# A transformer layer with routed experts on one core: loops written out, two rows for -max, transposed normalisation, and phase 1 reordered

### Which function is being tuned?

```python
xn = layernorm(x)                                  # x: 8 x 1024 x 256, fp32
# causal attention, 16 heads of 16
q, k, v = split(xn @ w_qkv)
scores = where(causal, q @ k.T / sqrt(256), -1e30)
attn = softmax(scores) @ v @ w_o
# routed experts: E = 8, top 2, capacity 1024, hidden 1024
logits = relu(xn @ rw1 + rb1) @ rw2 + rb2
vals, ids = top_k(logits, 2)
probs = softmax(vals)
pos = cumsum(one_hot(ids)) - 1                     # over all tokens
disp[ids, pos] += xn * (pos < 1024)
eo = relu(disp @ ew1 + eb1) @ ew2 + eb2
y = sum over the 2 choices of eo[ids, pos] * probs * (pos < 1024)
out = x + attn + y
```

### What does the change do?

All hardware loops become loops of the generating program, so that each engine's instructions stand once for every block and unit, and the loads and statistics of blocks that do not exist are left out. In phase 1 the counts of block n are computed behind the second router tile of block n + 1 (`places`), VectorE's work for them moves behind the next block's normalisation (`positions`), and all eight hidden tiles go to ScalarE. In phase 2 the negated maxima are two bf16 rows, not three, made by two operations instead of five; the attention output is transposed out of PSUM, multiplied by the reciprocal of its sums while transposed, and transposed back, and TensorE may write the bank again after the first transpose.

The diff, cut to its core (`choice`, `weights` and `positions` hold the operations of before, in the same order; of VectorE's old loop only its order is shown):

```diff
+MROWS = 2
...
-        GA, GD = 6, 8
+        ACT_M, DVE_M = (0, 1, 2, 3, 4, 5, 6, 7), ()
+        GA, GD = len(ACT_M) + 2, len(DVE_M) + 4
 
         def g_end(g):
 
             if g < 8:
-                return ("A", g // 2) if g % 2 == 0 else ("D", g // 2)
-            return ("A", 4 + g - 8) if g < 10 else ("D", 4 + g - 10)
+                return ("A", ACT_M.index(g)) if g in ACT_M else ("D", DVE_M.index(g))
+            return ("A", len(ACT_M) + g - 8) if g < 10 else ("D", len(DVE_M) + g - 10)
...
-            with pool.Fori(0, 2 * B // PB) as i:
+            for i in range(NB // PB):
                 for p in range(PB):
                     n = PB * i + p
-                    inverse_deviation(n + 2)
+                    if n + 2 < NB:
+                        inverse_deviation(n + 2)
...
-            with act.Fori(0, 2 * B // PB) as i:
+            for i in range(NB // PB):
                 for p in range(PB):
                     n = PB * i + p
-                    for m in range(0, 8, 2):
+                    for m in ACT_M:
                         act.wait_ge(g_ready, 14 * n + m + 1)
                         nc.scalar.activation(hT[:, m, :], ringG[(14 * p + m) % 4][:, :], ACT.Relu,
                                              bias=biasT[:, RB + m:RB + m + 1]).then_inc(g_act, 1)
-                    for c in range(KC):
-                        high(c, n + 1, (p + 1) % 2)
+                    if n + 1 < NB:
+                        for c in range(KC):
+                            high(c, n + 1, (p + 1) % 2)
...
-            with act.Fori(0, B) as b:
+            for b in range(B):
...
+            def rest(n, k):
+
+                dve.wait_ge(b1_done, 4 * n + k + 1)
+                dve.wait_ge(split_done, 4 * n + k + 1)
+                nc.vector.tensor_tensor(res[k][:, :], ringG[(14 * n + 10 + k) % 4][:, :],
+                                        qst[k][:, 0, :], ALU.subtract).then_inc(g_dve, 1)
...
+            def choice(n):
+
+                dve.wait_ge(s_ready, n + 1)
...
+                        rest(n, 1)
...
+                                        ).then_inc(m_ready, 1)
+                nc.vector.tensor_tensor(one["gap"][:, :], one["top1"][:, :], one["top0"][:, :], ALU.subtract
+                                        ).then_inc(gap_ready, 1)
...
-            with dve.Fori(0, 2 * B // PB) as i:
...
-                    hidden(1)
-                    hidden(3)
-                    q, times = later(i, p, 1, PB)
-                    normalize(n + 1, (p + 1) % 2, q, 16 + 128 * times)
-                    hidden(5)
-                    hidden(7)
-                        low(c, n + 1, (p + 1) % 2)
...
-                    rest(0)
...
-                    rest(2)
-                    rest(3)
...
-                    dve.wait_ge(p_ready, n + 1)
...
+            for n in range(NB):
+                if n:
+                    rest(n - 1, 2)
+                    rest(n - 1, 3)
+                    weights(n - 1)
+                if n + 1 < NB:
+                    q, times = (n + 1) % PB, (n + 1) // PB
+                    normalize(n + 1, (n + 1) % 2, q, 16 + 128 * times)
+                if n:
+                    positions(n - 1)
+                if n + 1 < NB:
                     for c in range(KC):
+                        low(c, n + 1, (n + 1) % 2)
+                if n + 2 < NB:
+                    statistics(n + 2, n % 2, n // 2 + 2)
+                dve.wait_ge(l_ready, n + 1)
+                nc.vector.tensor_copy(ltp[:, :], bL[:, :]).then_inc(lt_done, 1)
+                rest(n, 0)
+                choice(n)
+            rest(NB - 1, 2)
+            rest(NB - 1, 3)
+            weights(NB - 1)
+            positions(NB - 1)
...
-                dve.wait_ge(m_rows[h], 48 * (u + 1))
-                nc.vector.tensor_scalar(mparts[h][:, 0, :], bAV[0][0:16, 0:P], -1.0, None, ALU.mult)
-                nc.vector.tensor_scalar(nm[:, :], bAV[0][0:16, 0:P], -1.0, None, ALU.mult).then_inc(mn_ready, 1)
-                dve.wait_ge(mn_ready, M + 1)
-                nc.vector.tensor_tensor(nmr[:, :], nm[:, :], mparts[h][:, 0, :], ALU.subtract).then_inc(mp_step, 1)
-                dve.wait_ge(mp_step, 2 * M + 1)
-                nc.vector.tensor_copy(mparts[h][:, 1, :], nmr[:, :]).then_inc(mp_step, 1)
-                dve.wait_ge(mp_step, 2 * M + 2)
-                nc.vector.tensor_tensor(mparts[h][:, 2, :], nmr[:, :], mparts[h][:, 1, :], ALU.subtract
-                                        ).then_inc(mp_ready, 1)
+                dve.wait_ge(m_rows[h], 16 * MROWS * (u + 1))
+                top = bAV[0][0:16, 0:P]
+                nc.vector.tensor_scalar(mparts[h][:, 0, :], top, -1.0, None, ALU.mult).then_inc(mp_step, 1)
+                dve.wait_ge(mp_step, M + 1)
+                nc.vector.scalar_tensor_tensor(mparts[h][:, 1, :], top, -1.0, mparts[h][:, 0, :], ALU.mult, ALU.subtract
+                                               ).then_inc(mp_ready, 1)
...
-                D = 3 * (2 * u + c)
+                D = 3 * (2 * u + c) + 3
+                cells = den[:, :].rearrange("p (n r) -> p n r", r=32)
                 if stage == 0:
                     dve.wait_ge(av_done, 2 + NS * u + (4 if c == 0 else 12))
                     dve.wait_ge(att_done, 2 * u + c + 2)
                     nc.vector.transpose(den[:, :], bAV[c][:, :]).then_inc(den_ready, 1)
                 if stage == 1:
                     dve.wait_ge(den_ready, D + 1)
-                    nc.vector.reciprocal(rsum[:, :], den[:, :].rearrange("p (n r) -> p n r", r=32)[:, :, DH]
-                                         ).then_inc(den_ready, 1)
+                    nc.vector.reciprocal(rsum[:, :], cells[:, :, DH]).then_inc(den_ready, 1)
                 if stage == 2:
                     dve.wait_ge(den_ready, D + 2)
-                    nc.vector.transpose(rden[:, :].rearrange("p (n r) -> p n r", r=32),
-                                        rsum[:, :].rearrange("p (n a) -> p n a", a=1).to_broadcast([P, 16, 32])
-                                        ).then_inc(den_ready, 1)
+                    nc.vector.tensor_tensor(cells[:, :, 0:DH], cells[:, :, 0:DH],
+                                            rsum[:, :].rearrange("p (n a) -> p n a", a=1).to_broadcast([P, 16, DH]),
+                                            ALU.mult).then_inc(den_ready, 1)
                 if stage == 3:
                     dve.wait_ge(den_ready, D + 3)
                     dve.wait_ge(att_moved[c], 64 + 64 * u)
-                    nc.vector.tensor_tensor(att[c][:, :], bAV[c][:, :], rden[:, :], ALU.mult
-                                            ).then_inc(att_done, 1)
+                    nc.vector.transpose(att[c][:, :], den[:, :]).then_inc(att_done, 1)
...
+            def places(n):
+
+                pe.wait_ge(m_ready, n + 1)
+                pos = bR[:, 64:64 + TB * E]
+                for t in range(TB):
+                    d = pos[:, E * t:E * (t + 1)]
+                    mm(d, before[:, :], m8[:, t, :], start=True, stop=False)
+                    for tt in range(t):
+                        mm(d, onesb[:, :], m8[:, tt, :], start=False, stop=False)
+                    o = mm(d, onesb[:, :], carry[:, :], start=False, stop=True)
+                o.then_inc(p_ready, 1)
...
-            with pe.Fori(0, 2 * B // PB) as i:
+            for i in range(NB // PB):
...
+                        if m == 1 and n:
+                            places(n - 1)
+                    if n + 1 < NB:
+                        transposes(n + 1, (p + 1) % PB)
...
-                    pe.wait_ge(m_ready, n + 1)
-                    pos = bR[:, 64:64 + TB * E]
-                    for t in range(TB):
-                        d = pos[:, E * t:E * (t + 1)]
-                        mm(d, before[:, :], m8[:, t, :], start=True, stop=False)
-                        for tt in range(t):
-                            mm(d, onesb[:, :], m8[:, tt, :], start=False, stop=False)
-                        o = mm(d, onesb[:, :], carry[:, :], start=False, stop=True)
-                    o.then_inc(p_ready, 1)
+            places(NB - 1)
...
-                o = mm(bank[:, 0:nq], ks[g][0:KR + PARTS, kt // 4, j, P * (kt % 4):P * (kt % 4 + 1)],
-                       qs[g][0:KR + PARTS, c, j, q0 - 512 * c:512],
+                o = mm(bank[:, 0:nq], ks[g][0:KR + MROWS, kt // 4, j, P * (kt % 4):P * (kt % 4 + 1)],
+                       qs[g][0:KR + MROWS, c, j, q0 - 512 * c:512],
...
-                        pe.wait_ge(mn_ready, 2 * u + 2)
+                        pe.wait_ge(mp_ready, 1 + 2 * u + 2)
                     else:
-                        pe.wait_ge(att_done, 2 * u + 2)
+                        pe.wait_ge(den_ready, 6 * u + 1)
...
-                    if k[0] == "M":
-
-                        pe.wait_ge(att_done, 2 * u + (3 if k == "M0" else 1))
-                        if k == "M1":
-                            pe.wait_ge(mn_ready, 2 * u + 1)
+                    if k == "M1":
```

(130 more changed lines are left out.)

### What did one profiled run look like?

The page is one execution under the profiler, slowest core; times in us unless marked ns, Lnnn a source line. Parts: engine busy times, 40 slices in busy tenths (PEclk is TensorE's granted clock), DMA queues, the critical chain, the costliest instruction groups (busy, mean ns, idle before and its releaser), DMA issues. The chain is left out here.

```text
span 1965.6 us, 47438 instructions
## 1 busy us (share of the span) xinstructions
PE 1807.6 (92%) x12174; PEld 1145.7 (58%) x12174; DVE 1498.4 (76%) x4416; ACT 1128.7 (57%) x2373; POOL 839.4 (43%) x836
## 2 busy tenths in 40 slices
PE   5988989897799999999998999899899989989995
PEld 4766767675355556655655555566555556645653
DVE  4766666577788868878886888788688878878883
ACT  2333333233276756667776666677676756657772
POOL 4544545444543343334435344444443444334433
PEclk9999989898699989999999999999899999999997
DMA  9553544346546345343554544454546345444653
GB/s 302 172 172 118 161 139 139 117 148 169 112 69 116 62 91 92 71 82 68 112 90 86 94 72 86 70 104 77 93 67 114 58 86 96 80 87 68 109 90 54
DMA packets 165845, 205.95 MB, mean 105 GB/s; under 512 B 29307, under 2 KB 139523, under 8 KB 165456
## 3 DMA queue, kind: packets, MB, share of 16 engines
q1 hardware_dynamic: 140272, 180.00, 40.2%
q0 software_dynamic: 25312, 22.90, 7.5%
HBM read 119.89 MB, written 94.96 MB: 109 GB/s over the span
## 5 line engine op out<-in xcount | busy, mean ns | idle before, releaser
L860 ACT ACTIVATE pt<-bank 128x512 f32<-128x512 f32 (+3 forms) x1536 | 747.6, 493 | 441.8 <-PE bank L1358 410.0
L1121 DVE CUSTOM_DVE_ANT_0 bank<-bank,causal 128x128 f32<-128x128 f32 (+3 forms) x1056 | 517.7, 497 | 194.5 <-PE bank L1347 166.9
L1347 PE MATMUL bank<-ks,qs 96*128 96x512 bf16 (+3 forms) x1584 | 531.8, 336 | 36.6 <-DVE mxA L1121 14.3
L1358 PE MATMUL bank<-qs,ks 99*128 99x512 bf16 (+3 forms) x1536 | 524.9, 342 | 36.3 <-issue 23.5
L1124 DVE TENSOR_REDUCE mxB<-bank 128x1 f32<-128x512 f32 x528 | 349.5, 685 | 38.3 <-PE bank L1347 33.8
L1358 PEld LDWEIGHTS bank<-qs,ks 99*128 99x128 bf16 x1536 | 149.9, 98 | 334.1 <-ACT pt L860 240.1
L687 POOL TENSOR_SCALAR_AFFINE_SELECT pt<-pt 128x512 f32<-128x512 f32 x256 | 166.8, 651 | 386.8 <-ACT pt L860 386.4
L1379 PE MATMUL bank<-pt,vh 128*32 128x512 f32 (+3 forms) x3072 | 327.3, 498 | 0.1
L1347 PEld LDWEIGHTS bank<-ks,qs 96*128 96x128 bf16 x1584 | 157.2, 99 | 101.4 <-DVE mxB L1121 34.8
L710 POOL TENSOR_TENSOR hl<-hf,hh 128x512 fp32r<-128x512 f32 x128 | 162.7, 1277 | 35.0 <-ACT hh L901 35.0
L1249 PE MATMUL bank<-w2l,hh 128*128 128x256 f32 x512 | 173.4, 339 | 0.0
(11 more groups left out here) (162 smaller groups left out, 3396.6 us busy)
## 6 DMA issues: line engine op xcount, KB each, us to landing
ks<-qk_parts SPq DMA_DIRECT2D x204, 128.0 KB, 4.1
qs<-qk_parts SPq DMA_DIRECT2D x204, 128.0 KB, 6.4
qk_parts<-qst SPq DMA_DIRECT2D x64, 384.0 KB, 2.6
wstage<-in_L_ffn_ew_dram SPq DMA_DIRECT2D x18, 1024.0 KB, 6.2
vh<-v_ones SPq DMA_DIRECT2D x33, 512.0 KB, 3.5
v_ones<-vst SPq DMA_DIRECT2D x64, 256.0 KB, 3.0
xb<-in_L_attn_x_dram SPq DMA_DIRECT2D x18, 512.0 KB, 4.1
out_dram<-wob POOLq DMA_DIRECT2D x36, 256.0 KB, 4.6
```

Of the source, the lines that this page charges most:

```text
L860: nc.scalar.activation(pt[s % 2][:, j, 0:nq], bS2[j % 2][:, 0:nq], ACT.Exp, scale=RS).then_inc(exp_done, 1)
L1121: nc.vector.tensor_tensor_reduce(bank, bank, causal[:, 512 - nk:512], 1.0, LOWEST, ALU.add, ALU.max, accum_out=dst).then_inc(s1_max, 1)
L1347: o = mm(bank[:, 0:nk], qs[g][0:KR, qt // 4, j, P * (qt % 4):P * (qt % 4 + 1)], ks[g][0:KR, kc, j, 0:nk], start=True, stop=True)
L1358: o = mm(bank[:, 0:nq], ks[g][0:KR + PARTS, kt // 4, j, P * (kt % 4):P * (kt % 4 + 1)], qs[g][0:KR + PARTS, c, j, q0 - 512 * c:512], start ...
```

### How long did it take before?

| | before |
|---|---|
| median of 3 runs | 1965.79 us (1965.77 to 1968.31) |
| profiled execution, its own time | 1967.17 us |
| span in the profile | 1965.6 us |
| mean granted TensorE clock | 0.952 |
| TensorE matmul busy | 1807.6 us (92%) |
| VectorE busy | 1498.4 us (76%) |
| ScalarE busy | 1128.7 us (57%) |
| GpSimd busy | 839.4 us (43%) |

### Faster or slower?

New time over old: 0.9328, so faster.

The changed kernel takes 1834.83 us (median of 4 runs, 1834.43 to 1835.39), against 1967.05 us for the kernel before beside it (1965.77 to 1968.47). The ratio is 0.9328, 95% interval 0.9312 to 0.9344: 132 us less, and the two profiled spans differ by the same, 1965.6 - 1833.6 = 132.0 us.

A forecast was written before the change was run, and what follows sets the result against it. TensorE, over 90% busy, was taken to set the pace where the change acts in phase 1, VectorE not the main limit. Gains of 25 + 30 + 11 + 24 + 15 + 10 = 115 us lead from 1966 to 1850 us, range 1815 to 1892.

The forecast's parts named there:

- The waits for the choice: Phase 1, block ends: 15 of TensorE's 16 waits for VectorE's expert choice, 1.7 us each, should go: 25 us.
- The clock of phase 1: Phase 1: mean granted clock 0.91 loses 39 us in some 430; 30 us of it expected back.
- Jumps back in phase 1: Phase 1: written-out loops remove three waits of TensorE for VectorE, 11.4 us, counted as 11.
- Jumps back in phase 2 and the clock behind them: Phase 2: TensorE's seven waits at the jump back, 23.5 us, go; about 15 us of lost clock return.
- Less work for VectorE in phase 2: Phase 2: dropped -max steps, shorter normalisation multiply and earlier PSUM bank release; only 10 us counted, VectorE not main limit.
- Hidden tiles on ScalarE: Phase 1: four more hidden tiles per block on ScalarE, idle for over 60%, cost nothing on the path.
- The strongest rival, starved instruction fetch in straight-line code: Whole kernel: longer code starves several engines' fetch more than ten jumps did; with ring waits about 1985 us; slower 0.03.
- The other half of this rival: Phase 1, third router tile: late residual subtractions make new ring waits; part of the same 1985 us case, slower 0.03.

### Why was the prediction right, and which terms were off?

The main cause of the measured gain is that TensorE, which sets the pace of both phases, no longer stops for long: neither at the jumps back of the hardware loops nor for the top-2 choice at the end of each block of phase 1. Each stop cost its own time and then some microseconds at the lower clock. The kernel before with its loops alone written out took 1901.9 us, 63.8 us less in its two phases; the changed kernel with only the count matmuls (tokens per expert) put back to the end of their own block took 1882.8 us, against 1834.8 us, and its phase 1 was 45.6 us longer. Together that is 109.4 of the 132 us. The runs of the kernel before lie up to 10 us apart, so the first figure is uncertain by some microseconds.

- **The waits for the choice, forecast 25 us.** Right: with the counts back at the end of the block TensorE waited 25.8 us in 15 blocks.
- **The clock of phase 1, forecast 30 us.** Right in cause and nearly in size. TensorE's busy time in phase 1 fell by 31.8 us for almost the same products, while the mean clock rose from 0.91 to 0.98. With the counts put back phase 1 lost 19.8 us beyond the recorded waits; with seven products per block that nobody reads in the wait's place, and a gap as long as before, it was 17.7 us shorter again, which is the clock almost alone. With the loops alone written out phase 1 fell by 18.5 us, 11.4 of it waits, which leaves about 7.1 us for the clock behind the three jumps. These parts sum to some 25 to 27 us; the 5 to 7 us up to 31.8 were not resolved.
- **Jumps back in phase 1, forecast 11 us.** Right: the three waits of together 11.4 us left TensorE's list of waits, and the whole of phase 1 gained 68.4 us against a forecast sum of 66. Loops and counts together, taken alone, make 18.5 + 45.6 = 64.1 us of it; the other 4.3 us no run isolates.
- **Jumps back in phase 2 and the clock behind them, forecast 24 + 15 us.** The mechanism was right, the size was low: the loops alone were worth 45.3 us there. TensorE's busy time fell by 20.4 us with them, where 15 were put down for the clock. VectorE stood still at each of the seven jumps and at four of them a second time (2.27 to 3.19 us), so that TensorE met a second wait behind its own at three, for VectorE's maxima of the first half of the queries (0.63, 2.66 and 0.95 us, together 4.2 us), and the forecast had left those waits out.
- **Less work for VectorE in phase 2, forecast 10 us.** Half right, and that the sum came near is in part luck, since one of its two parts brought nothing. Two -max rows in place of three are worth 13.2 us of phase 2, the transposed normalisation nothing that shows (-0.4 us), although it takes 11.7 us off VectorE's busy time there (1095.0 with the old one, 1083.3 with the new) and releases the PSUM bank earlier. Both together are worth 15.4 us, the difference of phase 2 between the kernel with only its loops written out and the changed one; the 2.6 us between 15.4 and 12.8 were not resolved. That the -max operations count because they stand in one row between two score reductions (1.48 us against 0.51), while the normalisation is spread over four slots, fits the timelines, but no run moved them, so it is argued and not shown. That TensorE did not wait for the bank is shown: with the old normalisation its list of waits in phase 2 has none for the attention output.
- **Hidden tiles on ScalarE, forecast to cost nothing.** Right: with four of the eight back on VectorE phase 1 took 1.6 us more, less than the runs can tell apart.
- **The strongest rival, starved instruction fetch in straight-line code.** It did not come: TensorE has no wait for issue left in either phase, VectorE's fell from 54.0 to 3.0 us, and the two instruction queues moved 1.57 + 0.72 = 2.29 MB, before 1.82 + 1.23 = 3.05 MB. GpSimd's waits for issue rose from 73.3 to 95.4 us, and nothing of that shows in TensorE's waits. The other half of this rival, waits for the ring at the third router tile because VectorE subtracts the last residuals late, did not come either: in phase 1 TensorE's only wait is that of block 0. The Trainium skill, "Runtime: NRT & Kernel Launch", section "Instruction fetch mechanics", says that the prefetch is sequential and that a taken branch to a target outside its window makes the engine wait for a fetch; the traces agree in that TensorE waited for issue at all seven jumps of phase 2, 2.60 to 4.36 us each, and nowhere in the kernel with written-out loops. That it was a fetch that TensorE waited for they do not show.

The Trainium skill, "TensorE: Matmul & The Clock Gate", section "HAM oscillation — how this bites in real kernels", reckons the penalty of the lower clock as half of the time spent at it. The traces agree: the 128x512 products of phase 1 start 0.43 us apart at it and 0.23 us apart otherwise.

In all the forecast was a gain of 115 us and the measured one 132; of the 17 us between, about 12 lie in phase 2, where the clock behind the jumps, the waits behind VectorE's own stop and the -max operations were each put down too low; 2.4 us lie in phase 1 and 2.9 us in the passage and the tail, for which nothing was put down.

### What carries over to other kernels?

When TensorE sets the pace, price each of its stops as the wait plus the microseconds at the lower clock behind it: here a wait of 1.7 us cost 3.0 us (45.6 us over 15 blocks). Idle records alone price it too low. Put small products that wait for another engine behind work that is already there, and try hardware loops written out where the body is long and every engine jumps. Work taken from an engine that is not the limit counts only where the limiting engine waits for it, and its busy time does not tell that: two operations in place of five per set of maxima gave 13 us, a shorter normalisation gave none.

### What did the runs show of the hardware that was not expected?

- Behind a short stop the clock can fall late. In the changed kernel with the counts put back to the end of their block, TensorE resumes at 242.53 us after a wait of 1.77 us. Its products first start 0.23 us apart, and from 244.03 us 0.43 us apart for 3.0 us:

```profile
243.21 0.39 PE L1259 MATMUL bank<-xTl,rw1h 128*128 128x512 f32 x1
243.43 0.39 PE L1260 MATMUL bank<-xTh,rw1l 128*128 128x512 f32 x1
...
244.46 0.63 PE L1260 MATMUL bank<-xTh,rw1l 128*128 128x512 f32 x1
244.88 0.63 PE L1258 MATMUL bank<-xTh,rw1h 128*128 128x512 f32 x1
...
247.02 0.45 PE L1260 MATMUL bank<-xTh,rw1l 128*128 128x512 f32 x1
247.30 0.40 PE L1258 MATMUL bank<-xTh,rw1h 128*128 128x512 f32 x1
```

  Behind the longer stops at the jumps of phase 2 it was mostly low at once: in six of the seven passes the first 99x512 product took 0.60 or 0.61 us, and only in one, behind a wait of 2.67 us, the 0.39 us of full speed:

```profile
1230.12 0.39 PE L1358 MATMUL bank<-qs,ks 99*128 99x512 bf16 x1 [2.67 <-issue]
```

- Products whose result nobody reads made a kernel with a wait faster: 112 of them at 0.23 us each, 26 us of TensorE's time, took the place of 23 us of waiting (25.8 - 2.4) and saved 19.0 us (1863.8 against 1882.8 us). Moving the counts behind work that was there did better still (1834.8 us).
- A jump back is not one price: VectorE stood still for 6.25 us at a jump of phase 1; at the seven jumps of phase 2 TensorE stood still for 2.60 to 2.70 us in four and for 4.21 to 4.36 us in three.
